# W_v centred between the steps of the first group's statistics with V taken piece by piece, the gating-weight sum in the Q prologue, the selection of Q five pairs later

## The chip, the cores and the metric

The kernel runs on the 8 cores of one Trainium2 chip, and each core computes the output of 1024 of the 8192 tokens. A core has five engines with queues of their own: TensorE (PE; its weight loads are PEld), VectorE (DVE), ScalarE (ACT), GpSimd (POOL) and SyncE (SP). The metric is device microseconds of the slowest core.

## What is computed

One transformer layer: x + attention(layernorm(x)), and on that y + ffn(layernorm(y)). The attention has 16 query heads of 128 on 4 key heads, causal, over 4096 tokens; the feed-forward part has a base network and two of eight low-rank experts for each token. The change touches only the layernorm in front of the attention, K, V and Q, the order of work in the attention, and one constant for the choice of experts:

```
def _layernorm(x, axis=-1, eps=1e-5):
    m = jnp.mean(x, axis=axis, keepdims=True)
    v = jnp.var(x, axis=axis, keepdims=True)
    return (x - m) / jnp.sqrt(v + eps)
...
        q = (x @ wq + bq).reshape(B, S, H, D)
        k = (x @ wk + bk).reshape(B, S, HKV, D)
        v = (x @ wv + bv).reshape(B, S, HKV, D)
        scores = jnp.einsum('bqhgd,bkhd->bhgqk', q, k) * scale
        ...
        weights = jax.nn.softmax(scores, axis=-1)
        out = jnp.einsum('bhgqk,bkhd->bqhgd', weights, v)
...
        logits = x @ Wg.T
```

## The kernel before

**K and V.** A core needs K and V of all 4096 tokens of its sequence. They are taken in 8 groups of 512 tokens (`for j in range(NCK)`). The layernorm isn't applied to x ahead of the products. Instead W_k and W_v are centred: the column sums over the 2048 input channels, divided by 2048, are taken off (`centre`, L312 to L322), so that the mean of x drops out, and K and V are scaled by 1/std afterwards (`k_out`, L412; `v_mm`, L450). `centre` makes 16 matmuls with a matrix of ones into one PSUM bank, in four parts that each wait for their quarter of the weight, and then four VectorE instructions over 2048 columns each.

**Statistics.** `squares` (ScalarE, a quarter of x at a time) and `sums` (TensorE) add up x and x squared of a group. `moments` (L352) makes mean and mean square of them by two f32 products (L356, L357), and from these 1/std on ScalarE and VectorE in turn: Square, subtraction (L366), Ln, Exp. For the core's own two groups it also writes the two rows that `own_ln` needs (L373, L375). `turn_row` (L385) brings 1/std of these two groups into the layout by tokens that V needs, with four tiny products (L387) and a VectorE copy (L391). `k_norm` (L425) takes the squared key norms, for a bound on the scores.

**Order at the start.** Each engine has one queue in the order of the code, and a wait holds up all that is behind it. The order is written out by hand: W_k centred; the sum of the gating weights `wgt` (L474, 32 small products and one VectorE instruction, waiting for the last of the constants that SyncE loads); K of group 0 in four quarters, each with its squares and sums; moments; the four `k_out`; W_v centred; `turn_row`; `k_norm`; then V of group 0 in four passes of 128 tokens each. In group 0 `sums` and `squares` of group 1 stand between the V passes. GpSimd's queue loads W_k, x of group 0, W_v, x of group 1, each in quarters of 512 KB, and then three whole groups.

**Q prologue.** The projections of the first two heads run ahead of the attention (from L1075 on): `q_mm` (TensorE), `q_evac` and `q_norm` for each half of 512 queries.

**Attention.** Each of the 16 heads has 18 pairs of key tiles (`for j in range(NPR)`). At each j `scores` of pair j is issued (TensorE; exp on ScalarE), `outputs` of pair j - 3, and parts of the projection of head h + 2: its second half runs at j = 12 to 15 into the bank in which `q_norm` of its first half (j = 10) put the norms, so it waits for their maximum (L622, VectorE). `q_select` makes the queries of the mixed tiles of head h + 1 with six VectorE instructions (L653, L658); the first pair of head h + 1 waits for them.

**The end** (output projection, second layernorm, feed-forward part) isn't touched.

Of the kernel before, what the change touches and what calls it, by code (L numbers as in the profile page):

```python
# [12 lines left out]
AF = mybir.ActivationFunctionType  # L13
# [3 lines left out]
HID = 2048  # L17
# [85 lines left out]
def build_program():  # L103
# [61 lines left out]
    with es:  # L165
# [146 lines left out]
        def centre(w, toks, bank, key, free=()):  # L312
            for p in range(4):
# [3 lines left out]
                    for hc in range(4 * p, 4 * p + 4)], waits=[toks[p], ('dC1', d_c1), *free], inc='pe')  # L317
            for p in range(4):
                wv3 = w[:, p * 2048:(p + 1) * 2048].rearrange('p (c n) -> p c n', c=4)
                ctr_ve[(key, p)] = P.g('vector', [(lambda wv3: (lambda e: e.scalar_tensor_tensor(  # L320
                    wv3, bank[:, 0:512].rearrange('p (o n) -> p o n', o=1).to_broadcast([128, 4, 512]),
                    -1.0 / HID, wv3, op0=ALU.mult, op1=ALU.add)))(wv3)], waits=[('pe', pe)], inc='ve')  # L322
# [29 lines left out]
        def moments(j):  # L352
# [32 lines left out]
        def turn_row(j):  # L385

            pe = P.g('tensor', [(lambda t: (lambda e: e.matmul(  # L387
                mn_b[:, t:t + 1], rs_t[j % 2][0:1, t * 128:(t + 1) * 128], onf_sb[0:1, 0:1],
                start=True, stop=True, skip_group_check=True)))(t) for t in range(4)],
                waits=[('sc', rs_sc[j]), ('ve', ap_ve[(j, 'rb')])], inc='pe')  # L390
            tok_ld[j] = ('ve', P.g('vector', [lambda e: e.tensor_copy(rtok[j % 2], mn_b[:, 0:4])],  # L391
# [44 lines left out]
        def v_mm(j, sub):  # L436
            n = j * 4 + sub
            wts = [x_tok[j][3]]
            if n >= 2:
                wts.append(('ve', vev_ve[((n - 2) // 4, (n - 2) % 4)]))  # L440
            ms = [(lambda hc: (lambda e: e.matmul(  # L441
# [3 lines left out]
                for hc in range(NCH)]  # L445
            for p in range(4 if n == 0 else 1):
                part = ms[4 * p:4 * p + 4] if n == 0 else ms
                v_pe[j] = P.g('tensor', part, waits=wts + ([('ve', ctr_ve[('v', p)])] if n == 0 else []), inc='pe')
# [4 lines left out]
                waits=[('pe', v_pe[j]), tok_ld[j], ('dCon', d_consts)], inc='ve')  # L453
# [36 lines left out]
        for j in range(NCK):  # L490
            nxt = j + 1 < NCK
            if j:
                kpe = []
                for kv in range(NKV):
                    kpe.append(k_mm(j, kv))
                    if kv == 0:
                        moments(j)
# [1097 lines left out]
```

How the kernel before makes its waits and increments, by code:

```python
        def run(e, dst=dst, src=src, s=s):  # L75
            e.dma_start(out=dst, in_=src, allow_slow_non_contiguous=slow).then_inc(s, 16)
# [3 lines left out]
    def wait(self, eng, sem, v):  # L80
        if not v:
            return
        s = self.sems[sem]
        self.streams[eng].append(lambda e, s=s, v=v: e.wait_ge(s, v))
# [6 lines left out]
        def run(e, builders=tuple(builders), ws=ws, inc=inc, incn=incn):  # L91
            for sname, v in ws:
                e.wait_ge(sems[sname], v)
            last = None
            for f in builders:
                last = f(e)
            if inc is not None:
                last.then_inc(sems[inc], incn)
# [1368 lines left out]
        @blk.sync  # L1467
        def _(e):
            for f in P.streams['sync']:
                f(e)
            for i in range(NSTG):
                e.wait_ge(sems[f'oS{i}'], n_out[i])
```

## Time and profile before

| | us |
|---|---|
| median of 3 runs | 2484.03 |
| lowest and highest | 2432.39 and 2571.07 |
| profiled execution | 2433.44 |
| its span, slowest core (core 4) | 2431.9 |
| spans of the 8 cores | 2424.2 to 2431.9 |
| TensorE busy | 2328.4 (96%) |
| VectorE busy | 822.8 (34%) |
| ScalarE busy | 622.3 (26%) |

The profile shows one execution on its slowest core. Times in it count from the span's start. Matmuls are pipelined, so the durations of neighbours overlap: the pace is read from the starts. A wait is named by the engine and line that waited and the engine and line that ended it.

### The profile page before, as it was taken

How to read it: one execution, taken by the hardware profiler on the slowest of the kernel's cores; microseconds unless marked ns; L12 is line 12 of the kernel's file. 1: busy time of each engine (PE TensorE's matmuls, PEld its weight loads, DVE VectorE, ACT ScalarE, POOL GpSimd, SP SyncE). 2: the span in 40 equal slices, each digit the busy share in tenths (PEclk: the TensorE clock that was granted, in tenths of full speed). 3: DMA queues.
4: the chain of work that ended last, by engine and by line, in shares of the span. 5: the costliest groups of instructions: out<-in, count | busy, mean ns of one | idle time of the engine just before them, and what ended most of it. 6: DMA issues, size and time to landing. Idle time of an engine off the chain costs nothing.

```text
span 2431.9 us, 31999 instructions; the slowest of 8 cores (2424.2 to 2431.9 us)
## 1 busy us (share of the span) xinstructions
PE 2328.4 (96%) x11139; PEld 1017.0 (42%) x11364; DVE 822.8 (34%) x1505; ACT 622.3 (26%) x788; POOL 78.2 (3%) x148
## 2 busy tenths in 40 slices
PE   5799999999998999999999999999999999999999
PEld 2344433333333434444444444444444444444444
DVE  1532245555554245332333323111333333333111
ACT  1444437777777332111111110000111111110000
POOL 1000000000000000000000000000000000000000
PEclk9899999999999999999999999999999999999999
DMA  9624111111235770234432345777124432244862
GB/s 159 100 36 70 18 23 23 18 18 18 53 62 87 167 176 18 55 62 83 83 60 45 62 78 100 166 161 181 29 55 83 82 62 50 54 79 74 193 154 88
DMA packets 57285, 193.46 MB, mean 80 GB/s; under 512 B 10246, under 2 KB 14854, under 8 KB 48940
## 3 DMA queue, kind: packets, MB, share of 16 engines
q0 software_dynamic: 23808, 139.99, 32.9%
q1 hardware_dynamic: 33324, 51.40, 6.8%
q8 instruction: 99, 1.62, 0.3%
q14 instruction: 54, 0.44, 0.1%
HBM read 306.18 MB, written 25.18 MB: 136 GB/s over the span
## 4 chain that ended last, share of the span: by engine, by line
PE 87%; DVE 4%; DMA 3%; issue 3%; ACT 2%; SPq 1%; another core or an unknown queue 1%; DVEq 0%; ACTq 0%
PE pq L1224 31%; PE pq L1386 15%; PE pq L441 5%; PE pq L404 5%; PE pq L1251 4%; PE pq L1236 4%; PE pq L1302 4%; PE pq L685 4%; PE pq L852 4%; PE pq L590 4%; PE pq L733 4%; PE pq L751 1%; ACT wc_p L698 1%; DMA dw_ev<-xo_oc 1%; DVE wc_qv L658 1%
## 5 line engine op out<-in xcount | busy, mean ns | idle before, releaser
L1224 PE MATMUL pq<-dv_xln,dw_wsl 128*128 128x512 bf16 x3513 | 804.7, 379 | 4.3 <-ACT ds_s L1269 0.3
L1224 PEld LDWEIGHTS pq<-dv_xln,dw_wsl 128*128 128x128 bf16 x3584 | 350.2, 98 | 424.5 <-issue 3.7
L1386 PE MATMUL pq<-dx_x2s,dw_wsl 128*128 128x512 bf16 x1754 | 388.4, 379 | 5.3 <-DVE dx_stg L1404 1.9
L698 ACT ACTIVATE wc_p<-pq,gl_nb 128x1024 bf16<-128x1024 f32 (+4 forms) x288 | 290.7, 1040 | 92.0 <-PE pq L685 79.8
L1269 ACT ACTIVATE ds_s<-pq 128x512 bf16<-128x512 f32 x112 | 66.9, 597 | 937.4 <-PE pq L1251 882.6
L1286 DVE TENSOR_TENSOR ds_x<-ds_s,pq 128x512 bf16<-128x512 bf16 x108 | 74.3, 688 | 650.8 <-PE pq L1251 615.0
L1386 PEld LDWEIGHTS pq<-dx_x2s,dw_wsl 128*128 128x128 bf16 x1792 | 174.9, 98 | 216.0 <-issue 6.0
L733 PE MATMUL pq<-wc_p,pp_V 128*128 128x512 bf16 (+3 forms) x563 | 158.7, 362 | 0.6
L1404 DVE TENSOR_TENSOR dx_stg<-pq,dx_stg 128x512 f32<-128x512 f32 x64 | 41.6, 686 | 333.0 <-PE pq L1386 153.0
L590 PE MATMUL pq<-pp_xlnown,wc_wq 128*128 128x512 bf16 x499 | 130.5, 380 | 13.6 <-DVE gl_qmx L622 12.9
L1236 PE MATMUL pq<-dp_c,dw_wsl 128*128 128x512 bf16 x438 | 131.1, 379 | 2.2 <-DVE dp_d L1050 1.7
L1251 PE MATMUL pq<-dp_d,dw_wsl 128*128 128x512 bf16 x440 | 131.3, 379 | 1.6 <-DVE xg_x L1277 1.0
L1302 PE MATMUL pq<-ds_x,dw_wsl 128*128 128x512 bf16 x424 | 126.8, 379 | 0.4
L1262 ACT ACTIVATE ds_s<-pq 128x512 bf16<-128x512 f32 x112 | 66.4, 593 | 195.0 <-PE pq L1236 194.9
L852 PE MATMUL pq<-pp_acat,wo_w 128*128 128x512 bf16 x500 | 113.1, 379 | 2.9 <-DVE dw_ev L863 1.8
L685 PE MATMUL pq<-wc_q,pp_K 128*128 128x512 bf16 (+3 forms) x372 | 103.1, 358 | 4.6 <-ACT wc_rl L804 1.2
L441 PE MATMUL pq<-wkv_wv,wa_xr 128*128 128x512 bf16 x373 | 85.5, 379 | 0.9 <-issue 0.5
L404 PE MATMUL pq<-wa_xr,wkv_wk 128*128 128x512 bf16 x375 | 84.4, 379 | 0.5
L733 PEld LDWEIGHTS pq<-wc_p,pp_V 128*128 128x128 bf16 x576 | 55.7, 98 | 64.1 <-issue 2.0
L590 PEld LDWEIGHTS pq<-pp_xlnown,wc_wq 128*128 128x128 bf16 x512 | 49.2, 98 | 72.7 <-issue 19.9
L852 PEld LDWEIGHTS pq<-pp_acat,wo_w 128*128 128x128 bf16 x512 | 48.7, 98 | 65.5 <-issue 9.6
L1277 DVE TENSOR_TENSOR ds_x<-ds_s,pq 128x512 bf16<-128x512 bf16 x108 | 73.1, 677 | 6.5 <-PE pq L1236 6.5
(176 smaller groups left out, 1678.5 us busy)
## 6 DMA issues: line engine op xcount, KB each, us to landing
dw_wsl<-w_h POOLq DMA_DIRECT2D x56, 1216.0 KB, 9.4
dw_wsl<-w2b_h POOLq DMA_DIRECT2D x16, 960.0 KB, 9.9
dw_wsl<-w2a_h POOLq DMA_DIRECT2D x16, 896.0 KB, 8.4
wa_xr<-x_tiles POOLq DMA_DIRECT2D x6, 2048.0 KB, 40.6
wc_wq<-wq_h POOLq DMA_DIRECT2D x16, 512.0 KB, 5.4
dw_ev<-xo_oc SPq DMA_DIRECT2D x32, 256.0 KB, 6.1
wo_w<-wo_h POOLq DMA_DIRECT2D x16, 512.0 KB, 14.5
xres_d<-dw_ev SPq DMA_DIRECT2D x32, 256.0 KB, 5.5
```

The costliest lines, as they stand in the source:

```text
L404: return P.g('tensor', [(lambda hc: (lambda e: e.matmul(c_k[kv][:, 0:CK], wk_sb[:, hc * 512 + kv * 128: hc * 512 + (kv + 1) * 128], x_view ...
L441: ms = [(lambda hc: (lambda e: e.matmul(c_v[sub % 2][:, 0:512], x_view(j)[:, hc, sub * 128:(sub + 1) * 128], wv_sb[:, hc * 512:(hc + 1) * ...
L590: (lambda hc=hc: (lambda e: e.matmul(bank[:, 0:512], wq_sb[g % 2][:, hc * 128:(hc + 1) * 128], xlnown[:, hc * TOWN + half * 512: hc * TOWN ...
L685: return lambda e: e.matmul(b_s[r][:, off:off + n], K_sb[:, kv * S + kt * 128: kv * S + (kt + 1) * 128], mov, start=True, stop=True, skip_ ...
L698: lambda e: e.activation(out=ps[:, lo:hi], in_=b_s[r][:, lo:hi], func=AF.Exp, bias=nb[h % 2]),
L733: return lambda e: e.matmul(bank[:, q0:q0 + cols], V_sb[:, kt * 512 + kv * 128: kt * 512 + (kv + 1) * 128], ps[:, off:off + cols], start=f ...
L852: (lambda h: (lambda e: e.matmul(o_bank[m][:, 0:TD], wo_t[oc][:, h * 128:(h + 1) * 128], acat[:, half * NH * TD + h * TD: half * NH * TD + ...
L1224: ms = [(lambda hc, bank=bank, wo_=wo_: (lambda e: e.matmul(bank[:, 0:TD], w[:, wo_ + hc * 128: wo_ + (hc + 1) * 128], xln2[tt][:, hc * TD ...
L1236: done[n] = P.g('tensor', [(lambda eh, bank=bank, bo_=bo_, cc=cc: (lambda e: e.matmul(bank[:, 0:TD], w[:, bo_ + eh * 128: bo_ + (eh + 1) * ...
L1251: return [(lambda eh: (lambda e: e.matmul(bank[:, 0:TD], w[:, bo_ + eh * 128: bo_ + (eh + 1) * 128], dd[:, eh * TD:(eh + 1) * TD], start=F ...
L1302: return P.g('tensor', [(lambda eh: (lambda e: e.matmul(pb[4 + 2 * k + eh][:, 0:TD], w[:, OA2 + eh * 128: OA2 + (eh + 1) * 128], x2buf(n, ...
L1386: ms.append((lambda j=j, t=t: (lambda e: e.matmul(banks[t][:, 0:TD], w[:, j * 128:(j + 1) * 128], x2s[:, j * 2 * TD + t * TD: j * 2 * TD + ...
```

## The change

`centre` is taken apart into `col_sums` (the matmuls) and `centre` (one quarter on VectorE), `turn_row` into the products and `turned` (the copy), `v_mm` into the matmuls (from any piece to any other) and `v_out` (the evacuation). `moments` takes a function `put` that is called twice between its steps. With these the order at the start becomes: W_k centred; K of group 0 with squares and sums; column sums of W_v; a ScalarE copy of them into `rs_t[1]`; moments with the first two quarters of W_v centred between its steps; the first two V chunks in four pieces, with `turn_row` and the last two quarters of W_v between them; then the `k_out` with the first two `v_out` among them, and the last two V passes with the rest of the sums and squares of group 1. The last sums of group 1 now stand behind its first K pass.

The gating-weight sum becomes `gate_sums`, is written into another bank (`st_b`), and is called in the Q prologue behind `q_evac(0, 1)`; the first projection into that bank, `q_mm(1, 1)`, waits for it. `q_select(h + 1)` moves from j = 8 to j = 13.

```diff
-        def moments(j):
+        def moments(j, put=(lambda i: None)):
...
             s = P.g('scalar', [lambda e: e.activation(out=rs, in_=mn_b[:, 0:CK], func=AF.Square)],
                     waits=wts, inc='sc')
+            put(0)
             v = P.g('vector', [lambda e: e.scalar_tensor_tensor(
                 rs, st_b[:, 0:CK], EPS, rs, op0=ALU.add, op1=ALU.subtract)], waits=[('sc', s)], inc='ve')
+            put(1)
...
-        sw_pe = P.g('tensor', [
-            (lambda hc: (lambda e: e.matmul(pb[5][0:32, 0:1], wgt_sb[:, hc * 32:(hc + 1) * 32], ocf_sb,
-                                            start=(hc == 0), stop=(hc == NCH - 1), skip_group_check=True)))(hc)
-            for hc in range(NCH)
-        ], waits=[('dCon', d_consts)], inc='pe')
...
         for p in range(4):
             squares(0, p)
             kpe = [k_mm(0, kv, 4 * p, 4 * p + 4) for kv in range(NKV)]
             sums(0, p)
-        moments(0)
+        tot = col_sums(wv_sb, wv_tok, c_v[1])
+        wvs = P.g('scalar', [lambda e: e.activation(out=rs_t[1], in_=c_v[1][:, 0:512], func=AF.Copy)],
+                  waits=[tot], inc='sc')
+        moments(0, lambda i: centre(wv_sb, i, rs_t[1], ('sc', wvs), 'v'))
+        for sub in range(2):
+            v_mm(0, sub, 0, 4)
+        trn = turn_row(0)
+        squares(1, 0)
+        for p in range(1, 4):
+            if p >= 2:
+                centre(wv_sb, p, rs_t[1], ('sc', wvs), 'v')
+            if p == 2:
+                turned(0, trn)
+            vpe = [v_mm(0, sub, 4 * p, 4 * p + 4) for sub in range(2)]
         for kv in range(NKV):
             k_out(0, kv, kpe[kv])
-        centre(wv_sb, wv_tok, c_v[1], 'v', [('ve', sw_ve)])
-        turn_row(0)
+            if kv < 2:
+                v_out(0, kv, vpe[kv])
+        sums(1, 0)
+        squares(1, 1)
+        v_out(0, 2, v_mm(0, 2))
+        sums(1, 1)
         k_norm(0)
-        for j in range(NCK):
+        squares(1, 2)
+        v_out(0, 3, v_mm(0, 3))
+        sums(1, 2)
+        squares(1, 3)
+        for j in range(1, NCK):
...
                 kpe.append(k_mm(j, kv))
                 if kv == 0:
+                    if j == 1:
+                        sums(1, 3)
                     moments(j)
...
+        def gate_sums():
+
+            pe = P.g('tensor', [
+                (lambda hc: (lambda e: e.matmul(st_b[0:32, 8:9], wgt_sb[:, hc * 32:(hc + 1) * 32], ocf_sb,
+                                                start=(hc == 0), stop=(hc == NCH - 1), skip_group_check=True)))(hc)
+                for hc in range(NCH)
+            ], waits=[('dCon', d_consts), ('ve', km_done)], inc='pe')
+            return P.g('vector', [lambda e: e.tensor_scalar_mul(nsw[0:32, 0:1], st_b[0:32, 8:9], -1.0)],
+                       waits=[('pe', pe), ('ve', z_ve)], inc='ve')
...
         q_evac(0, 1)
+        q_first[(1, 1)] = gate_sums()
         q_mm(1, 0, 0, NCH)
...
-                if h + 1 < NH and j == 8:
+                if h + 1 < NH and j == 13:
                     q_select(h + 1)
```

## Rows read from the trace of the kernel before

**Rows 1.** The page: span, and busy time by engine.
```profile
span 2431.9 us, 31999 instructions; the slowest of 8 cores (2424.2 to 2431.9 us)
...
PE 2328.4 (96%) x11139; PEld 1017.0 (42%) x11364; DVE 822.8 (34%) x1505; ACT 622.3 (26%) x788; POOL 78.2 (3%) x148
```

**Rows 2.** Waits of TensorE, whole span: who <- whom: us in total, times, longest.
```profile
PE pq L590 <- DVE gl_qmx L622: 12.9, 14, 1.0
PE pq L474 <- DMA gl_bo<-bo_h: 12.1, 1, 12.1
PE pq L430 <- DVE gl_rtok L391: 10.2, 1, 10.2
PE pq L685 <- ACT wc_p L698: 9.8, 16, 1.5
```

**Rows 3.** Timeline to 55 us: start, us, engine line op tiles [idle before <-releaser].
```profile
22.91 8.88 DVE L320 SCALAR_TENSOR_TENSOR wkv_wk<-pq,wkv_wk 128x2048 bf16<-128x2048 f32 x4 [22.91 <-PE pq L314]
25.70 1.28 ACT L331 ACT_TABLE_LOAD   x1 [25.70 <-DMA pp_xlnown<-x_tiles]
...
34.91 1.84 PE L474 MATMUL pq<-gl_ocf,gl_wgt 128*32 128x1 f32 x32 [12.11 <-DMA gl_bo<-bo_h]
...
42.90 3.63 PE L404 MATMUL pq<-pp_xlnown,wkv_wk 128*128 128x512 bf16 x16
...
47.01 3.63 PE L404 MATMUL pq<-pp_xlnown,wkv_wk 128*128 128x512 bf16 x15
```

**Rows 4.** Timeline of GpSimd: issue of the last quarter of W_v.
```profile
8.29 0.63 POOL L76 DMA_DIRECT2D wkv_wv<-wv_h  x1
```

**Rows 5.** DMA issues about then: queue, count, KB each, median us to landing.
```profile
wkv_wv<-wv_h POOLq DMA_DIRECT2D x1, 512.0 KB, 42.3
```

**Rows 6.** Timeline from 55 us: first group, moments to squares.
```profile
56.35 1.10 PE L356 MATMUL pq<-gl_stA,gl_selm 128*128 128x512 f32 x2 [1.06 <-DVE gl_stA L354]
...
58.40 0.60 ACT L364 ACTIVATE wa_rs<-pq 128x512 f32<-128x512 f32 x1 [9.25 <-PE pq L357]
59.10 0.69 DVE L366 SCALAR_TENSOR_TENSOR wa_rs<-pq,wa_rs 128x512 f32<-128x512 f32 x1 [3.00 <-ACT wa_rs L364]
...
61.34 0.69 DVE L373 SCALAR_TENSOR_TENSOR pp_V<-pq,wa_rs 128x512 bf16<-128x512 f32 x1 [1.55 <-ACT wa_rs L369]
...
62.51 1.02 PE L387 MATMUL pq<-gl_onf,wa_rs 1*128 1x1 f32 x8 [0.75 <-DVE pp_V L375]
63.12 0.69 ACT L416 ACTIVATE pp_K<-pq,gl_bk 128x512 bf16<-128x512 f32 x1 [1.88 <-DVE pq L412]
...
68.55 1.89 ACT L331 ACTIVATE wa_sqr<-pp_xlnown 128x2048 bf16<-128x2048 bf16 x1
```

**Rows 7.** Timeline at 96 us: moment products of group 1.
```profile
96.27 1.02 PE L356 MATMUL pq<-gl_stA,gl_selm 128*128 128x512 f32 x2
```

**Rows 8.** Windows: us, PE PEld DVE ACT POOL busy (x), PEclk (granted clock), DMA share, GB/s.
```profile
63.60:73.70 10.10, 0.00 (x0) 0.00 (x0) 10.01 (x7) 6.25 (x9) 0.00 (x0) 0.56 0.99 157
```

**Rows 9.** Timeline of one attention head, pairs 8 to 14.
```profile
490.49 0.59 PE L685 MATMUL pq<-wc_qv,pp_K 128*128 128x512 bf16 x2 [0.53 <-ACT wc_p L698]
...
492.90 0.87 DVE L653 TENSOR_SCALAR wc_qv<-wc_q,gl_vsel 128x512 bf16<-128x512 bf16 x3
...
493.20 0.38 PE L618 MATMUL pq<-wc_csq,gl_onb 128*128 128x512 bf16 x1
...
495.86 0.68 DVE L622 TENSOR_REDUCE gl_qmx<-pq 128x1 f32<-128x512 f32 x1
...
496.69 0.81 PE L590 MATMUL pq<-pp_xlnown,wc_wq 128*128 128x512 bf16 x3 [0.95 <-DVE gl_qmx L622]
...
504.01 0.75 DVE L603 TENSOR_SCALAR wc_q<-pq,gl_bq 128x512 bf16<-128x512 f32 x1 [4.50 <-PE pq L590]
```

**Rows 10.** Timeline of the Q prologue.
```profile
335.57 0.59 PE L618 MATMUL pq<-wc_csq,gl_onb 128*128 128x512 bf16 x1 [3.21 <-DVE wc_csq L612]
```

**Rows 11.** Timeline of TensorE in a late head.
```profile
747.30 0.80 PE L685 MATMUL pq<-wc_qv,pp_K 128*128 128x512 bf16 x2 [1.46 <-ACT wc_p L698]
```

More of the change, by code:

```diff
@@ L310, in load_w, with col_sums @@
                                          src[:, p * 2048:(p + 1) * 2048], sem=f'd{tag}{p}')) for p in range(4)]
-        def centre(w, toks, bank, key, free=()):
+        def col_sums(w, toks, bank):
             for p in range(4):
@@ L316, in centre @@
                     start=(hc == 0), stop=(hc == NCH - 1), skip_group_check=True)))(hc)
[L317 to L322, printed above, removed]
+                    for hc in range(4 * p, 4 * p + 4)], waits=[toks[p], ('dC1', d_c1)], inc='pe')
+            return ('pe', pe)
+        def centre(w, p, total, tok, key):
+            wv3 = w[:, p * 2048:(p + 1) * 2048].rearrange('p (c n) -> p c n', c=4)
+            ctr_ve[(key, p)] = P.g('vector', [lambda e: e.scalar_tensor_tensor(
+                wv3, total.rearrange('p (o n) -> p o n', o=1).to_broadcast([128, 4, 512]),
+                -1.0 / HID, wv3, op0=ALU.mult, op1=ALU.add)], waits=[tok], inc='ve')
         def sq_slot():
@@ L444, in v_mm, with v_out @@
                 start=(hc == 0), stop=(hc == NCH - 1), skip_group_check=True)))(hc)
[L445 to L448, printed above, removed]
+                for hc in range(lo, hi)], waits=wts, inc='pe')
+            return v_pe[j]
+        def v_out(j, sub, pe):
             ci = j * 4 + sub
@@ L452, in v_mm @@
                 op0=ALU.mult, op1=ALU.add)],
-                waits=[('pe', v_pe[j]), tok_ld[j], ('dCon', d_consts)], inc='ve')
+                waits=[('pe', pe), tok_ld[j], ('dCon', d_consts)], inc='ve')
         def own_ln(j, p):
@@ new lines, in build_program @@
+        sums(1, 0)
+        squares(1, 1)
+        v_out(0, 2, v_mm(0, 2))
+        sums(1, 1)
+        k_norm(0)
+        squares(1, 2)
[3 more added lines that the diff above has]
+        for j in range(1, NCK):
+            nxt = j + 1 < NCK
+            kpe = []
+            for kv in range(NKV):
+                kpe.append(k_mm(j, kv))
+                if kv == 0:
+                    if j == 1:
+                        sums(1, 3)
+                    moments(j)
+                if kv == 1 and nxt:
+                    squares(j + 1, 0)
+                if kv >= 1:
+                    k_out(j, kv - 1, kpe[kv - 1])
+                if j == 1 and kv == 2:
+                    turned(1, turn_row(1))
+                if j <= 2:
+                    own_ln(j - 1, kv)
+            k_out(j, NKV - 1, kpe[NKV - 1])
@@ L509, in build_program @@
             for sub in range(4):
-                v_mm(j, sub)
+                v_out(j, sub, v_mm(j, sub))
                 if nxt:
                     sums(j + 1, sub)
-                if sub == 1 and j:
+                if sub == 1:
                     k_norm(j)
```

35 lines of the change are left out of this document (10 added, 25 removed).

## The prediction

> **What bounds the kernel now.** I read the page first. TensorE is busy for 96% of the slowest core's span of 2431.9 us [rows 1], so a change can only give time where TensorE stands still or runs at its lower clock. The second view was the list of waits of TensorE over the whole span. The change goes for three of its lines [rows 2]: the matmuls of the query projection (L590) waited 12.9 us in 14 waits for a row maximum on VectorE (L622), the gating-weight sums (L474) waited 12.1 us for a small constant, and the key norms (L430) waited 10.2 us for a copy on VectorE (L391). The fourth line there, the scores (L685) waiting 9.8 us for ScalarE, is no target. The third view was the timeline of the first 97 us, for what lies around the second and third wait; the fourth was the timeline of one attention head, for the first.
>
> **The gating-weight sum at the start.** It stands in front of the first K matmuls in TensorE's queue and waits for all constants: it starts at 34.91 after 12.11 us of idling [rows 3]. What the K matmuls themselves need is there much earlier. The first quarter of x has landed when ScalarE wakes at 25.70. The first quarter of W_k is centred at about 25.2, because four centrings take 8.88 us from 22.91, 2.2 each; the last is done at 31.8 [rows 3]. So after the change K starts at about 25.9 and not at 36.75 (34.91 + 1.84). No transfer is added or moved, in SyncE's queue nor in GpSimd's; the wait for the constants (over at 34.9) now stands first in front of the moment products of group 0, which come far later.
>
> How long K then takes comes from the same rows. The first pass with its sums took 42.90 - 36.75 = 6.2 us, since TensorE came out of a pause at its lower clock; a later pass with its sums takes 47.01 - 42.90 = 4.1 [rows 3]. So a restart costs 2.1 us. K ends at 25.9 + 6.2 + 3 x 4.1 = 44.4. The input could stop that: the four quarters of x and the four of W_v come one after another through GpSimd's queue, the first at 25.7 and the last at 8.29 + 42.3 = 50.6 [rows 4, 5], so 3.6 us apart, and the fourth quarter of x is there at about 36.4 (an estimate from these two). Its pass begins at 40.2, later than that, so x doesn't hold it.
>
> **W_v is what comes late next.** Before, its column sums ran after the statistics and found all four quarters landed. Now they stand in front of the moments of the first group in TensorE's queue, and the fourth quarter lands at 50.6. So TensorE finishes three quarters, waits, and behind this wait stand the moments and everything that follows from them. Some 6 us of the 10.8 won at the start go here. With 0.3 for the hand-over and 0.9 for four matmuls (3.63 for 16, [rows 3]) the sums end at 51.8.
>
> **The centring of W_v.** Before, it ran as one block on VectorE, as long as that of W_k, with TensorE idle beside it for 10.2 us [rows 2]. Now two of the four pieces lie between the steps of the statistics. From the sums (51.8): the ScalarE copy out of PSUM 0.6 (nearest row L364, 0.60; 1.28 more if the new function needs a table load such as the one in front of the first Square [rows 3], which I leave to the range), piece 0 until 54.8. Meanwhile the two moment products take 56.35 to 58.40, 2.05, so Square starts at 53.9 and the subtraction 0.7 later, but VectorE is free only at 54.8. Then piece 1 runs until 57.6, beside Ln and Exp, which alone need 61.34 - 59.10 = 2.2 after the subtraction [rows 6]; the cost of putting it there is 0.6. The row for the tokens (L387) follows 1.2 after L373 starts, at 58.8, and takes 1.0 [rows 6]. Pieces 2 and 3 are centred by 63.1; each is followed by eight V matmuls of 1.8 us together, which fit under the next centring. The first V chunk is complete at 64.2, the second at 65.0.
>
> **The new stall behind it.** VectorE's queue now holds K chunk, V chunk, K chunk, V chunk. The second K chunk is scaled at 65.0 to 65.6, and ScalarE needs 5.43 / 4 = 1.36 for each of three more chunks and 1.89 for the squares queued behind them [rows 6]: those squares are ready at 71.7. TensorE is done with the third V pass at 69.1, so it waits 2.7 us there. Then come sums, key norms and the last V pass with sums (0.6 + 0.5 + 4.1), K of group 1 with the sums that now stand behind it (4.1), and 1.06 of waiting for the copy of the statistics, as in the first group [rows 6]: the moment products of group 1 start at 82.1. Before they start at 96.27 [rows 7]. With the clock high throughout, the first part gives 14.2 us.
>
> **The clock.** It does not stay high. In the pause from 63.6 to 73.7 the granted clock is 0.56 on average, near the lower of the two levels (1.2 GHz) [rows 8]. In a late head two score matmuls after a pause of 1.46 us take 0.80, where two after a pause of 0.53 take 0.59 [rows 9, 11]. The new W_v stage has pauses of about 1 and 2.7 us with only 0.9 us of matmuls between them, and two more, of 1 and 2 us, behind the moments; so it is closer to the first two of these rows than to the single pause of 1.06 at L356, after which the moments came at full pace [rows 6]. Upper price: the last column sums and the moment products at half rate, 0.9 + 1.9, and one restart of 2.1 for the V pieces, 4.9; lower price nothing. Since the moment products may be reached by the restart already, I take 4.5. The first part then gives 14.2 - 4.5 = 9.7. The stall of 2.7 us in front of the sums of group 1 could make it fall once more; I don't count that, because there the matmuls before and after are whole passes.
>
> The Trainium skill, "TensorE: Matmul & The Clock Gate", section "HAM oscillation — how this bites in real kernels", speaks against the new order: bursts of matmuls with waits for data between them start at the low rate again each time. Rows 8, 10 and 11 agree with it. [...]
>
> **The sum moved into the Q prologue.** It now lies between two query passes, with nothing to hide it: 32 products, 1.84 us where they ran at the low clock [rows 3], at least half of that at the high one. I take 1.3. The later wait for the squared queries, 3.21 us [rows 10], depends on the VectorE chain behind it, which moves by the same amount.
>
> **The selection of Q five pairs later.** At j = 8 six VectorE instructions run from 492.90 to 495.86. The norm of the new query half ends on TensorE at about 493.6, but its maximum stands behind the selection and starts at 495.86, and TensorE waits 0.95 for it [rows 9]. Without the selection in front the maximum is done near 494.3, while TensorE asks for it at 495.74: the whole wait goes. At j = 13 VectorE is idle for 4.50 before 504.01 [rows 9], and 2.96 of selection fit. Its result is asked for only by the next head's first pair, behind the last four pairs of this one. All 14 waits are alike (12.9 / 14 = 0.92), so I take 12.3 of 12.9; bounds 0 and 12.9.
>
> **The sum.** -9.7 - 12.3 + 1.3 = -20.7 us. On the profiled execution: span 2431.9 - 20.7 = 2411.2, and 1.5 around it (2433.4 - 2431.9) gives 2412.7, rounded 2413. That execution lies by the fastest of the runs shown (2432.39); their median of 2484.03 is 2% above it. The forecast is for an execution like the profiled one.
>
> **Rivals.** (1) The clock stays high through the W_v stage: the pauses are single and under 3 us. For it speaks L356 after its pause of 1.06 [rows 6]; against it rows 8 and 11. It gives 2433.4 - 14.2 - 12.3 + 1.3 = 2408.2.
> (2) The clock falls twice, also in the new 2.7 us stall. For it speaks the prologue: after the pause of 3.21 us one norm product takes 0.59, and 0.38 in a head [rows 9, 10]; against it, whole passes lie on both sides. Another restart of 2.1 goes: 2433.4 - 7.6 - 12.3 + 1.3 = 2414.8. [...]
> (3) The wait of the query matmuls only changes its name: with VectorE out of the way TensorE asks for the next scores 0.9 earlier and meets ScalarE, for which it already waits 9.8 us elsewhere [rows 2]. Against it, these waits come 16 times, once a head, and the one in the head shown stands before the ninth pair, at 490.49 [rows 9], not where the wait goes. It gives 2433.4 - 9.7 + 1.3 = 2425.0.
> (4) Slower: the selection at j = 13 pushes the evacuation of the second query half (L603, 504.01) and with it the norm at the next head. It decides once the selection starts over 1.5 us later than the idle time allows (4.50 - 2.96), and costs TensorE every further microsecond in 14 heads; beyond some 1.5 us a head (20.7 / 14) the kernel is slower than before, 2434 or more. Nothing in the trace queues there.
>
> **Chances.** The forecast 0.45, rival 1 0.2, rival 2 0.2, rival 3 0.12, rival 4 0.03. The first three cases and the bounds of the moved sum (0.9 to 1.84) and of the clock span 2407 to 2417; W_v may land a microsecond or two off, which counts in full. I give 2405 to 2421, which leaves out rivals 3 and 4. All cases but part of the fourth lie within 2% of the time before (48.7 us), about what a measurement of this kernel can tell from no change: faster 0.03, same 0.95, slower 0.02.
>
> **What would show it.** Right: the first K matmul near 26, the last column sum of W_v waiting for its transfer near 51, the moment products of group 1 between 82 and 89, no line L590 <- L622 left, about 30 products of 1 to 2 us in the prologue. Wrong: K still waiting after 30; the last W_v quarter landing after 53; a wait of L685 on ScalarE or of L618 on VectorE that has grown by several microseconds in the heads; the V pieces at full pace right after the pause (rival 1).

## The result and the profile after

The changed kernel takes 2404.72 us (2404.59, 2404.72 and 2405.80), against 2432.39 and 2433.33 before in the same comparison: a ratio of 0.9886, with a 95% interval from 0.9857 to 0.9914. It is faster, by 1.1%, so within the 2% that count as no change. One execution of 2708.18 us, in which one die ran at a lower clock, is left out, as such executions are below. The forecast was 2413 and its range began at 2405, so the middle one of the three times lies just under it. The profiled execution took 2404.59 us, and its slowest core is now core 3.

The page after, for [rows 1]: TensorE is listed as busy for 13 us more in a shorter span, but 225 of its products have no record in the trace of before (11139 against 11364 weight loads), so these two can't be subtracted.

```profile
span 2403.0 us, 32226 instructions; the slowest of 8 cores (2397.0 to 2403.0 us)
...
PE 2341.4 (97%) x11364; PEld 1017.2 (42%) x11364; DVE 824.7 (34%) x1505; ACT 622.5 (26%) x789; POOL 78.3 (3%) x148
```

The waits of TensorE over the whole span, for [rows 2] (who <- whom: us in total, times, longest):

```profile
...
PE pq L720 <- ACT wc_p L733: 9.8, 16, 1.5
...
PE pq L346 <- ACT wa_sqr L333: 4.1, 2, 3.0
PE pq L314 <- DMA wkv_wv<-wv_h: 3.9, 2, 2.3
PE pq L411 <- DVE wkv_wk L322: 2.6, 1, 2.6
...
PE pq L392 <- ACT wa_sqr L333: 2.0, 1, 2.0
```

All three waits that the change went for are gone. The scores' wait for ScalarE, now L720, is the same 9.8 in 16, so nothing of the query wait was handed to it (rival 3). New at the start are the wait of the first K product for the centring of W_k (L411, 2.6), which is what is left of the wait for the constants, and behind it the waits for W_v (L314), for the squares in front of the sums (3.0 of the 4.1 of L346) and of the token row's products (L392, 2.0); a further one, of 0.90, is in the timeline alone. The timeline of TensorE on core 3 shows them in place (start, us, engine line op tiles [idle before <-releaser]). Its lines answer to [rows 3, 6, 7]:

```profile
25.33 5.97 PE L411 MATMUL pq<-pp_xlnown,wkv_wk 128*128 128x512 bf16 x16 [2.56 <-DVE wkv_wk L322]
...
48.39 1.02 PE L314 MATMUL pq<-wkv_wv,gl_onb 128*128 128x512 bf16 x4 [2.28 <-DMA wkv_wv<-wv_h]
51.05 1.86 PE L314 MATMUL pq<-wkv_wv,gl_onb 128*128 128x512 bf16 x4 [1.64 <-DMA wkv_wv<-wv_h]
...
56.15 1.89 PE L450 MATMUL pq<-wkv_wv,pp_xlnown 128*128 128x512 bf16 x8 [0.90 <-DVE wkv_wv L322]
60.01 1.07 PE L392 MATMUL pq<-gl_onf,wa_rs 1*128 1x1 f32 x8 [1.98 <-ACT wa_sqr L333]
...
75.08 0.61 PE L346 MATMUL pq<-pp_xlnown,gl_onb 128*32 128x512 bf16 x2 [3.02 <-ACT wa_sqr L333]
...
76.48 4.31 PE L450 MATMUL pq<-wkv_wv,pp_xlnown 128*128 128x512 bf16 x16
...
86.51 1.10 PE L359 MATMUL pq<-gl_stA,gl_selm 128*128 128x512 f32 x2 [1.06 <-DVE gl_stA L357]
```

The windows of the same stretch (busy time of PE, PEld, DVE, ACT, POOL; then the granted clock) answer to [rows 8]. At three places, behind the waits for W_v, behind the 1.98 us in front of the token row and in the 3.02 us in front of the sums, the clock is at 0.50, its lower level:

```profile
51.00:52.70 1.70, 1.65 (x4) 0.77 (x5) 0.00 (x0) 0.00 (x0) 0.00 (x0) 0.50 1.14 170
...
61.00:63.00 2.00, 2.00 (x6) 0.74 (x6) 2.00 (x3) 0.00 (x0) 0.00 (x0) 0.50 1.07 164
...
75.00:76.40 1.40, 1.32 (x12) 0.35 (x12) 0.00 (x0) 0.00 (x0) 0.00 (x0) 0.50 1.25 222
76.40:80.70 4.30, 4.30 (x20) 1.65 (x16) 0.69 (x1) 3.71 (x2) 0.00 (x0) 0.82 0.97 152
```

**Where the time went.** Both slowest cores can be cut at the same places: the first moment product of group 1, the first score, the first product of the output projection, the first and last of the feed-forward part. Two of these cuts of after, in the timeline of TensorE (L720 scores, L887 output projection):

```profile
327.46 1.27 PE L720 MATMUL pq<-wc_q,pp_K 128*128 128x512 bf16 x4
...
757.33 1.04 PE L887 MATMUL pq<-pp_acat,wo_w 128*128 128x512 bf16 x4
```

and the same two of before:

```profile
335.94 1.27 PE L685 MATMUL pq<-wc_q,pp_K 128*128 128x512 bf16 x4
...
784.25 1.03 PE L852 MATMUL pq<-pp_acat,wo_w 128*128 128x512 bf16 x4 [0.16 <-issue]
```

| stretch, us | before, core 4 | after, core 3 | change | forecast |
|---|---|---|---|---|
| start, to the moments of group 1 | 96.3 | 86.5 | -9.8 | -9.7 |
| from there to the first score | 239.7 | 241.0 | +1.3 | +1.3 |
| attention, to the output projection | 448.3 | 429.9 | -18.4 | -12.3 |
| from there to the feed-forward part | 148.4 | 146.6 | -1.9 | 0 |
| feed-forward part | 1494.5 | 1494.4 | -0.1 | 0 |
| sum | | | -28.9 | -20.7 |

The changes are taken before rounding. The start and the prologue came out at the forecast's numbers on these two cores. Nearly the whole miss of 8.2 us is in the attention (6.1) and in a stretch that the change doesn't touch (1.9): there the eight cores differ from 144.3 to 148.4 before and from 144.3 to 147.4 after, and core 4 before had the longest. That is the spread of cores and no gain.

### The profile page after: what moved, and what is told of

It reads as the page before. It is cut to its first block, busy times and chain, and to the rows that moved or that the text cites. A ratio compares the mean times of both kernels' runs of the same rounds, so it can differ in the third digit from the quotient of the medians.

```text
span 2403.0 us, 32226 instructions; the slowest of 8 cores (2397.0 to 2403.0 us)
## 1 busy us (share of the span) xinstructions
PE 2341.4 (97%) x11364; PEld 1017.2 (42%) x11364; DVE 824.7 (34%) x1505; ACT 622.5 (26%) x789; POOL 78.3 (3%) x148
## 4 chain that ended last, share of the span: by engine, by line
PE 90%; DMA 4%; ACT 2%; issue 2%; DVE 1%; POOL 0%; DVEq 0%; ACTq 0%; SPq 0%; POOLq 0%
PE pq L1259 32%; PE pq L1421 15%; PE pq L720 5%; PE pq L450 5%; PE pq L768 4%; PE pq L411 4%; PE pq L1286 4%; PE pq L1271 4%; PE pq L1337 4%; PE pq L887 4%; PE pq L625 4%; DMA wkv_wv<-wv_h 2%; PE pq L786 2%; ACT wc_p L733 1%; PE pq L1075 1%
## 5 line engine op out<-in xcount | busy, mean ns | idle before, releaser
L733 ACT ACTIVATE wc_p<-pq,gl_nb 128x1024 bf16<-128x1024 f32 (+4 forms) x288 | 290.6, 1040 | 74.0 <-PE pq L720 63.7
L887 PE MATMUL pq<-pp_acat,wo_w 128*128 128x512 bf16 x512 | 114.6, 379 | 1.9 <-DVE dw_ev L898 1.8
L720 PE MATMUL pq<-wc_q,pp_K 128*128 128x512 bf16 (+3 forms) x384 | 105.7, 358 | 2.3 <-ACT wc_rl L839 1.2
L411 PE MATMUL pq<-wa_xr,wkv_wk 128*128 128x512 bf16 x384 | 84.9, 379 | 0.0
L887 PEld LDWEIGHTS pq<-pp_acat,wo_w 128*128 128x128 bf16 x512 | 48.7, 98 | 65.5 <-issue 9.6
## 6 DMA issues: line engine op xcount, KB each, us to landing
dw_wsl<-w_h POOLq DMA_DIRECT2D x56, 1216.0 KB, 10.2
wo_w<-wo_h POOLq DMA_DIRECT2D x16, 512.0 KB, 14.6
```

The lines of the kernel that those rows point to most:

```text
L411: return P.g('tensor', [(lambda hc: (lambda e: e.matmul(c_k[kv][:, 0:CK], wk_sb[:, hc * 512 + kv * 128: hc * 512 + (kv + 1) * 128], x_view ...
L720: return lambda e: e.matmul(b_s[r][:, off:off + n], K_sb[:, kv * S + kt * 128: kv * S + (kt + 1) * 128], mov, start=True, stop=True, skip_ ...
L733: lambda e: e.activation(out=ps[:, lo:hi], in_=b_s[r][:, lo:hi], func=AF.Exp, bias=nb[h % 2]),
L887: (lambda h: (lambda e: e.matmul(o_bank[m][:, 0:TD], wo_t[oc][:, h * 128:(h + 1) * 128], acat[:, half * NH * TD + h * TD: half * NH * TD + ...
```

## Experiments

Each is measured against runs of the kernel before on the same chip, whose median is 2432.7 to 2433.6 us in each series. "Start", "prologue" (first Q product to first score) and "attention" are the stretches of the table, given over all eight cores of one profiled execution. For the two ends: before 94.7 to 98.5, 18.1 and 447.9 to 448.4; after 84.2 to 86.8, 19.3 and 429.8 to 431.5.

**The three parts alone.** First the selection alone:

```
-                if h + 1 < NH and j == 8:
+                if h + 1 < NH and j == 13:
```

> The kernel before with the selection at j = 13 and nothing else. Theory: the whole surplus of the attention part is the selection's. From the first score product to the first output projection 448 becomes about 430 us (18.6 less), because a listed wait of 0.95 costs 1.11 from start to start (the matmul ahead of it still shows 0.16 of its end) and ten exponentials no longer come 0.27 late; total about 18 us under the kernel before, near 2415. Rival: the selection gives only the 12.9 us of the list, and the other 6 come from the shifted start or the clock: attention part 435, total near 2420.

Ratio 0.9937 [0.9917, 0.9957], 2416.32 to 2417.96 us. Start and prologue are as before, attention is 431.5 to 432.0: 16.4 us shorter in the mean of the cores, where the forecast had 12.3 and could not pass 12.9. That is most of the surplus, as the theory has it, and not all of it. The late exponentials stayed: those that ScalarE starts late and that its list puts down to a V product, 8 to 10 on a core.

The gating-weight sum alone, moved into the Q prologue as in the change:

```
-        sw_pe = P.g('tensor', [ ... 32 products ... ], waits=[('dCon', d_consts)], inc='pe')
...
+        q_first[(1, 1)] = gate_sums()
```

> The kernel before with the gating-weight sum in the Q prologue and nothing else. Theory A (parts hinder each other): K starts near 25.5 and ends near 44, the moments don't wait for W_v as they stand in front of its column sums, so nearly all of the 11 us at the start stays: moment products of group 1 near 85 to 87 instead of 94.7 to 98.5, prologue 1.3 longer, total 9 to 10 us under the kernel before; then the new order of W_v and V would have brought next to nothing by itself. Theory B (parts add up): the gate sum alone brings little, since W_v's transfer at 50.6 holds the rest, and the order of W_v is needed: moment products of group 1 later than 90, total under 5 us less.

Ratio 0.996 [0.9944, 0.9976], 2421.8 to 2424.56 us: theory A. Start 84.4 to 87.3: all of the gain that the full change has there. The old wait still stands in it, in one piece (timeline of TensorE, core 4):

```profile
64.37 0.62 PE L430 MATMUL pq<-wa_sqr,gl_onb 128*32 128x512 bf16 x4 [10.23 <-DVE gl_rtok L391]
...
87.27 1.02 PE L356 MATMUL pq<-gl_stA,gl_selm 128*128 128x512 f32 x2
```

The new order of W_v and V alone, with the gating sum back at the start and the selection at j = 8 (against the changed kernel):

```
+        sw_pe = P.g('tensor', [ ... 32 products ... ], waits=[('dCon', d_consts)], inc='pe')
...
-        q_first[(1, 1)] = gate_sums()
+        q_first[(1, 1)] = km_done
...
-                if h + 1 < NH and j == 13:
+                if h + 1 < NH and j == 8:
```

> The changed kernel with the gating-weight sum back in front of K and the selection back at j = 8: the new order of W_v and V alone. Theory A: W_v has landed when its sums are asked for, so no wait for its transfer; the stall of 10.2 us goes and comes back in part as the stall in front of the sums of group 1 (about 2.7) and as later moments; moment products of group 1 5 to 8 us sooner than before (88 to 92), prologue and attention as before, total 5 to 8 us less. Theory B (W_v's transfer isn't what limits the changed kernel): it brings the same here as in the changed kernel beside the gate sum, that is at most 1 us.

Ratio 0.9981 [0.997, 0.9992], 2426.49 to 2430.35 us. Start 90.7 to 93.5, 4 us less than before, which is short of theory A and more than theory B allows; prologue 18.1; attention 447.4 to 447.7.

So the two parts of the start are worth 10.3 and 3.9 us alone and 10.9 together, in the mean of the cores. Beside the moved sum, the large rewrite of W_v and V is worth 0.6 at the start, which the spread of one kernel's starts covers. The profile after says why: it exchanges one wait of 10.2 us for four of 3.9 (in two), 0.9, 2.0 and 3.0, which is 9.8 us. The clock is low behind either (0.63 from 64 to 72 us in the kernel with the sum alone).

**The changed kernel with its first part taken out, or with the sum back at the start.** These two close the set. Gating sum and selection, W_v and V in the old order (against the kernel with the sum alone):

```
-                if h + 1 < NH and j == 8:
+                if h + 1 < NH and j == 13:
```

> The kernel before with the gating-weight sum in the Q prologue and the selection at pair 13, and with W_v's centring and V in their old order: the changed kernel without its first part. Theory A (the new order of W_v and V adds nothing beside the other two; terms add up): first moment product of group 1 at 84 to 87 us as in the changed kernel, prologue 19.4 us, attention 429.5 to 431.5 us, time 2404 to 2406 us. Theory B (the late exponentials of the kernel before, one in about every second head with 1.1 to 2.1 us on ScalarE, go away only with the new order of W_v and V, as the runs so far have it): start the same, attention 431.4 to 432.5 us, 7 to 10 such waits on each core, time 2406 to 2407.5 us.

Ratio 0.9893 [0.987, 0.9917], 2407.93 and 2408.11 us. Start 83.5 to 87.3, as expected; attention 432.3 to 432.8 with eight late exponentials on a core: theory B, a little above its numbers.

New order and selection, gating sum at the start, which is the kernel with the new order alone and this line:

```
-                if h + 1 < NH and j == 8:
+                if h + 1 < NH and j == 13:
```

> The changed kernel with the gating-weight sum back at the start, ahead of the first squares. Theory A (the gating-weight sum at the start costs about 6 us there, which the new order of W_v alone does not give back; terms add up): first moment product of group 1 at 90.5 to 93.5 us, prologue 18.1 us, time 2409 to 2412 us. Theory B (the time of the start depends on W_v's transfer alone): 84 to 87 us and 2403 to 2405 us. For the late exponentials: if they go with the order of W_v and V, attention is 429.5 to 431 us and none is seen; if not, 431.4 to 432.5 us.

Ratio 0.9903 [0.9883, 0.9922], 2409.4 to 2410.7 us. Start 90.2 to 92.5: theory A. On its slowest core the sum waits for the constants as in [rows 3], and everything is 6 us later than after:

```profile
35.21 1.84 PE L484 MATMUL pq<-gl_ocf,gl_wgt 128*32 128x1 f32 x32 [12.30 <-DMA gl_bo<-bo_h]
...
92.55 1.10 PE L359 MATMUL pq<-gl_stA,gl_selm 128*128 128x512 f32 x2 [1.06 <-DVE gl_stA L357]
```

Its attention is 430.5 to 430.9 with 0 to 2 late exponentials. Up to here all kernels with the old order of W_v have 8 to 10 late exponentials on a core, and all with the new one 0 to 2.

**One ScalarE operation more.** The start ends some 240 us ahead of the attention, so the order there is an unlikely cause. But the new order brings one ScalarE instruction more, the copy of the column sums (788 to 789 in the pages). So the kernel with gating sum and selection alone got one short copy at the start, whose output nobody reads:

```
+        P.g('scalar', [lambda e: e.activation(out=rs_t[1][:, 0:128], in_=onb_sb, func=AF.Copy)],
+            waits=[('dC1', d_c1)], inc='sc')
         centre(wv_sb, wv_tok, c_v[1], 'v')
```

> The kernel of the run with the gating-weight sum and the selection alone (W_v and V in their old order), with one short copy more on ScalarE at the start, whose output is overwritten unread. The kernels with the new order of W_v and V have one ScalarE operation more than those with the old one (789 against 788), the copy of the column sums. Theory A (the late exponential of about every second head goes by where the exponentials stand in ScalarE's instruction stream, so one instruction more at the start is enough): 0 to 2 exponentials in the attention held behind a V product, attention 430 to 431.5 us, time about 2405 us. Theory B (it goes by the order of W_v and V on TensorE or by the data's timing): 7 to 10 such waits on each core and 432.3 to 432.9 us as in that run, time about 2407 us.

2404.99 us, in one execution; attention 430.3 to 430.6 on all cores, 0 or 1 late exponentials: theory A. That is the time of the changed kernel without its rewrite of W_v, and 2.1 us less attention than without the copy. The changed kernel with the same copy in front of its own:

```
+        xc = P.g('scalar', [lambda e: e.activation(out=rs_t[1][:, 0:128], in_=onb_sb, func=AF.Copy)],
+            waits=[('dC1', d_c1)], inc='sc')
         wvs = P.g('scalar', [lambda e: e.activation(out=rs_t[1], in_=c_v[1][:, 0:512], func=AF.Copy)],
-                  waits=[tot], inc='sc')
+                  waits=[tot, ('sc', xc)], inc='sc')
```

> The changed kernel with one further short copy on ScalarE at the start (two more than the kernel before), whose output is overwritten unread. Theory A (the place in ScalarE's instruction stream decides): the late exponentials can come back or stay away, or move to another pair; attention anywhere from 429.8 to 433 us, and the exponentials' idle differs from the changed kernel's. Theory B (the new order of W_v and V decides): attention 429.8 to 431.5 us and 0 to 1 such waits, as in the changed kernel.

2408.95 us, in one execution; attention 431.8 to 432.8, about 2 us longer than after: theory A. Only 0 or 1 exponentials on a core are late behind a V product now; the stop has moved. The timeline of ScalarE at the same point of a head on core 3, first gating sum and selection (788 operations: the stop in front of the third exponential, 0.16 idle):

```profile
476.95 0.20 ACT L641 ACTIVATE gl_qmx<-gl_qmx 128x1 f32<-128x1 f32 x1
477.09 2.12 ACT L701 ACTIVATE wc_p<-pq,gl_nb 128x1024 bf16<-128x1024 f32 x2
479.37 3.12 ACT L701 ACTIVATE wc_p<-pq,gl_nb 128x1024 bf16<-128x1024 f32 x3 [0.16 <-PE pq L736]
```

the same with one copy (789: five in a row),

```profile
474.25 0.20 ACT L643 ACTIVATE gl_qmx<-gl_qmx 128x1 f32<-128x1 f32 x1
474.39 5.26 ACT L703 ACTIVATE wc_p<-pq,gl_nb 128x1024 bf16<-128x1024 f32 x5
```

and the changed kernel with a copy (790: in front of the first), with its waits in the attention below:

```profile
472.42 0.20 ACT L675 ACTIVATE gl_qmx<-gl_qmx 128x1 f32<-128x1 f32 x1
472.84 5.26 ACT L735 ACTIVATE wc_p<-pq,gl_nb 128x1024 bf16<-128x1024 f32 x5 [0.22 <-issue]
```

```profile
PE pq L722 <- ACT wc_p L735: 11.8, 16, 1.5
ACT wc_p L735 <- issue: 1.5, 7, 0.2
```

The first exponential of the five is the one that TensorE waits for in each head, so there its delay is listed: 11.8 us where after has 9.8. With 788 operations the stop hits the third; TensorE's next scores then start 0.71 after the V products ahead of them (479.92 to 480.63), where with 789 it is 0.44 (477.22 to 477.66). That loses 0.27 in such a head, and the list of TensorE's waits shows none of it (9.8 too). The list puts the stop with 788 down to a V product, but that is not its cause: with 789 the same exponential starts at 476.40, ahead of the end of that product (476.08 + 0.43).

The traces tell more. Number the records of ScalarE from 0, its waits for semaphores (which the timeline leaves out) among them. In the attention of all four kernels with 788 operations (before, the selection alone, the gating sum alone, both) a stop lies right in front of the records 443, 571, 699 and so on to 1211, always 128 apart, on every one of the eight cores; with 790 it lies in front of the same seven. From the start of the record ahead to theirs it takes 0.33 to 0.35 us, where the same place of the head between takes 0.06. A head has 64 records, so that is every second head. With 789 these numbers fall on the second of the five exponentials, which has to wait for the first one anyway. So the stop goes by the place in ScalarE's own stream, not by what W_v or V do. What ScalarE does in it, no row names ("issue" is time without a wait that the profile shows).

**The clock at the start.** The changed kernel with 33 unread products on TensorE in its pauses:

```
+        def fill(bank, n, waits=()):
+            P.g('tensor', [ ... n products of onb_sb with wk_sb into bank ... ], waits=waits)
...
-        tot = col_sums(wv_sb, wv_tok, c_v[1])
+        tot = col_sums(wv_sb, wv_tok, c_v[1], (0, 0, 9, 8))
...
+        fill(st_b, 5, [('sc', rs_sc[0])])
         trn = turn_row(0)
...
         v_out(0, 2, v_mm(0, 2))
+        fill(mn_b, 11, [tok_ld[0]])
         sums(1, 1)
```

> The changed kernel with 33 more matmuls that nobody reads, put where TensorE waits: 9 and 8 between the last quarters of W_v's column sums, 5 in front of the products of the token row, 11 in front of the second sums of group 1. Theory (the pauses lower the clock and that costs 2 to 4.5 us at the start): the granted clock stays at 1.00 from 45 to 80 us, and the moment products of group 1 start near 82 to 83 on every core, where the changed kernel has 84.2 to 86.8; total 2 to 4 less. Rival (the pauses cost only themselves): same start times within 0.5, or later by the time of the added matmuls (up to 2).

Ratio 0.9879 [0.9862, 0.9896], 2401.95 to 2405.36 us, which alone does not tell it from the changed kernel; the starts do. Start 82.0 to 83.5: 82.6 in the mean against 85.2, as the theory has it. The windows of core 3 at the first two of the three places above stand at full clock, as does every core from 33 to 322 us:

```profile
51.00:52.70 1.70, 1.70 (x8) 0.84 (x7) 0.00 (x0) 0.60 (x1) 0.00 (x0) 1.00 1.21 182
61.00:63.00 2.00, 2.00 (x11) 0.92 (x10) 2.00 (x2) 0.00 (x0) 0.00 (x0) 1.00 1.13 193
```

So the low clock cost 4.0 us on core 3 (86.5 to 82.5) and 2.6 in the mean. The number of one core is rough: the kernel with the selection at j = 10, below, has the start of the changed kernel and shows 83.6 to 88.6 for it.

**Another order for W_v.** The changed kernel with the moment products ahead of W_v's column sums:

```
+        moments(0)
         tot = col_sums(wv_sb, wv_tok, c_v[1])
...
-        moments(0, lambda i: centre(wv_sb, i, rs_t[1], ('sc', wvs), 'v'))
+        for p in range(4):
+            centre(wv_sb, p, rs_t[1], ('sc', wvs), 'v')
+            vpe = [v_mm(0, sub, 4 * p, 4 * p + 4) for sub in range(2)]
```

> The changed kernel, with the moment products of group 0 and the eviction of K put ahead of W_v's column sums, and the centring pieces, V's pieces, and the squares and sums of group 1 woven together behind them. In the changed kernel W_v's column sums wait for the transfer of W_v at 48.4 and 51.1 us and hold everything behind them on TensorE until the first moment product of group 1 at 84.2 to 86.8 us. Theory A (what holds the start is TensorE waiting in program order, at 0.50 of the clock in places): the moment chain of group 0 runs beside the transfer, first moment product of group 1 at 77 to 80 us, time 2396 to 2400 us. Theory B (W_v's transfer and the work behind it hold the start, and the moment chain was hidden beside them): first moment product of group 1 at 84 to 87 us and 2404 to 2406 us. Theory C (a new stop of TensorE for V's centred pieces or for the evictions, with a lower clock behind it): above 87 us and above 2406 us.

Ratio 0.9878 [0.9859, 0.9897], 2403.19 to 2405.35 us. Start 80.7 to 82.1 on seven cores but 85.0 on core 6, which ends last; neither theory A's 77 to 80 nor B. What holds it is what theory C names, at a smaller price: W_v no longer holds the moments, but V waits for its pieces, and on core 6 the V passes behind both waits run at 0.50 (8 products in 3.57 us), on the other seven only those behind the first:

```profile
56.36 6.05 PE L450 MATMUL pq<-wkv_wv,pp_xlnown 128*128 128x512 bf16 x16 [3.65 <-DVE wkv_wv L322]
...
65.91 3.57 PE L450 MATMUL pq<-wkv_wv,pp_xlnown 128*128 128x512 bf16 x8 [3.16 <-DVE wkv_wv L322]
```

So that kernel got products to fill these two waits:

```
+        fill(c_v[0], 16)
         for p in range(4):
+            if p == 2:
+                fill(st_b, 13, [('sc', rs_sc[0])])
             centre(wv_sb, p, rs_t[1], ('sc', wvs), 'v')
```

> The kernel with the moment products ahead of W_v's column sums, with 29 unread products more on TensorE in its two waits for the centring pieces (3.65 and 3.16 us on the slowest core), so that the clock has no pause to fall behind. Theory A (the granted clock of 0.50 to 0.60 behind those waits is what kept that kernel's slowest core late, its first moment product of group 1 at 85.0 us against 80.7 on the fastest): all cores at 78 to 80.5 us, clock 0.99 or more from 52 us on, time 2399 to 2402 us. Theory B (the pieces or the transfer set the order and the clock costs nothing there): 81 to 85 us and 2403 to 2405 us.

Ratio 0.987 [0.9853, 0.9888], 2400.87 to 2401.54 us: 3.7 us below the changed kernel in the medians and the fastest of all, though the intervals of the two ratios overlap, with the start at 79.7 to 81.6 on every core: theory A. Its attention, 431.2 to 431.7, is 1 us longer than without the fill. The granted clock shows where: on all eight cores it is at 0.50 once more in a late head, between 715 and 722 us, and without the fill on core 6 alone. The run below has such a stretch on four cores, with 431.5 to 431.6, and none on the other four, with 429.9 to 430.5. Why it comes on one core and not on another isn't settled.

**How late the selection must be.** The changed kernel with:

```
-                if h + 1 < NH and j == 13:
+                if h + 1 < NH and j == 10:
```

> The changed kernel with the selection of Q at pair 10 in place of pair 13, which is behind the row maximum of the second half of Q in VectorE's queue and with room ahead of the head that reads it. Theory A (what cost the time before was the six operations of the selection standing ahead of the squares and the maximum in VectorE's queue; where behind them they stand is free): score to first output projection product 430 to 432 us on each core, time 2404 to 2406 us. Theory B (five pairs are needed; at pair 10 the operations stand ahead of the eviction of the second half of Q at pair 15, or of an addition for the outputs, and hold TensorE): attention 435 us or more, time 2410 us or more.

Ratio 0.9887 [0.9868, 0.9907], 2405.93 to 2407.51 us, at the upper end of theory A and above it; attention 429.9 to 431.6: theory A, as at j = 13. In VectorE's timeline the maximum (L657) now stands in front of the six operations, and 4.24 us are still free ahead of the next evacuation (L638):

```profile
478.32 0.69 DVE L657 TENSOR_REDUCE gl_qmx<-pq 128x1 f32<-128x512 f32 x1 [0.43 <-PE pq L653]
478.93 0.87 DVE L688 TENSOR_SCALAR wc_qv<-wc_q,gl_vsel 128x512 bf16<-128x512 bf16 x3
479.91 2.08 DVE L693 SCALAR_TENSOR_TENSOR wc_qv<-wc_q,gl_vsel,wc_qv 128x512 bf16<-128x512 bf16 x3
...
487.54 0.75 DVE L638 TENSOR_SCALAR wc_q<-pq,gl_bq 128x512 bf16<-128x512 f32 x1 [4.24 <-PE pq L625]
```

What helped was the order behind the maximum, not the distance. Rival 4 was far off.

## Why the prediction was wrong

**The step that failed is the price of the query wait**: "so I take 12.3 of 12.9; bounds 0 and 12.9". The mechanism was right, since the wait is gone and no other took its place; but the sum of the idle that the profile lists is not the most that a removed wait can return. The timeline of TensorE before, at one of the 14, leads up to the product of [rows 9] at 496.69:

```profile
494.71 0.59 PE L733 MATMUL pq<-wc_p,pp_V 128*128 128x512 bf16 x2
495.15 0.59 PE L685 MATMUL pq<-wc_qv,pp_K 128*128 128x512 bf16 x2
```

and after, at the same place:

```profile
480.65 0.59 PE L768 MATMUL pq<-wc_p,pp_V 128*128 128x512 bf16 x2
481.08 0.59 PE L720 MATMUL pq<-wc_qv,pp_K 128*128 128x512 bf16 x2
481.51 0.81 PE L625 MATMUL pq<-pp_xlnown,wc_wq 128*128 128x512 bf16 x3
```

In unbroken work the next pair of products starts 0.43 after the one before, 0.16 ahead of its listed end of 0.59. The prediction let TensorE ask for the maximum at 495.74, which is that listed end; it could have gone on at 495.58. Before a wait the next pair doesn't start 0.43 on: 496.69 - 495.15 = 1.54, which is 1.11 more than 0.43, while the list says 0.95. So each wait cost 0.16 more than listed, 14 x 0.16 = 2.2, and 12.9 becomes 15.1. Laid side by side product by product, core 3 of before and of after (both with every record) give 14.95 at these 14 places. The runs with the gating sum, with and without the selection, give 447.5 - 432.6 = 14.9. The Trainium skill's page "Perfetto Trace Analysis", section "Tensor Engine Instruction (MATMUL, LD_WEIGHTS)", says that a product's bar runs from the reading of its operand to an estimated end. These rows agree: neighbouring bars overlap by 0.16, and idle counted between bars leaves that out.

**What the forecast put at nothing** is, first, the stop of ScalarE in every second head, some 2.1 us (432.6 to 430.5 with one copy more, and 2.1 at eight places in the same comparison product by product). It was in the trace of before: its exponentials list 8 to 10 waits behind a V product (L733) on each core, 1.4 to 2.2 us in sum. No part of the change touches it on purpose; it went with the 789th instruction. While the query wait stands it costs nothing: in the kernel with the new order alone, where it is gone too, the list gives that wait 14.6 to 14.8 us on the eight cores, against 12.6 to 12.9 before, and the attention stays at 447.5. So the selection is worth 14.9 with the stop in both kernels and 16.8 (447.5 to 430.8, before rounding) with the stop in neither.

Second, the clock in a late head. Before, all eight cores have a stretch at 0.50 between 745 and 754 us; its score products, 0.80 long, are [rows 11], which the prediction read for the price of a low clock only. After, core 5 alone has one, and its attention is the longest, 431.5. First the windows of the slowest core before, with the granted clock behind the five engines; then the line of after that answers to [rows 11]: the same pause of 1.46, and the products at full pace.

```profile
747.60:751.00 3.40, 3.40 (x13) 1.01 (x12) 2.23 (x6) 2.38 (x3) 0.00 (x0) 0.51 1.09 173
```

```profile
722.43 0.59 PE L720 MATMUL pq<-wc_qv,pp_K 128*128 128x512 bf16 x2 [1.46 <-ACT wc_p L733]
```

On core 3 1.6 us come back there, and 0.6 are lost to the low clock at the start of the attention. With 15.0 and 2.1 that makes 18.0 of the 18.3 by which the attention of core 3 is shorter; the last 0.3 is open. Nothing here shows why the clock fell there before: the runs with the selection alone and with the gating sum alone have no such stretch on any core, and this is why the selection alone has 16.4 and not 14.9.

Third, the stretch behind the attention, 1.9 us, is the spread of the cores. Of the 8.2 us the query wait makes 2.7, the stop 2.1, the clock and the rest of the attention 1.3, the spread 1.9. No single one of them would have taken the time out of the range.

**What held.** K starts at 25.33 (25.9 forecast). The last quarter of W_v is waited for until 51.05 (50.6 and 0.3 for the hand-over). The moments of group 1 start at 86.51, against 82.1 with a high clock plus 4.5 for its fall; with the pauses filled they start at 82.50 on the same core, so the path is right there. That the clock's 4.0 comes so near 4.5 is luck in part: the 4.5 was for one fall in the W_v stage, and core 3 has three stretches at 0.50 that cost 4.0 together, and 2.6 in the mean of the cores. The new stall in front of the sums is 3.02 (2.7; the working has two slips of 0.1, this one, where 71.7 - 69.1 is 2.6, and 40.2 for 40.3, and neither matters). The moved sum shows in the Q prologue as a line of its own (32 products, L562), and the wait behind it, [rows 10], kept its 3.21:

```profile
315.47 1.17 PE L562 MATMUL pq<-gl_ocf,gl_wgt 128*32 128x1 f32 x32
...
327.08 0.58 PE L653 MATMUL pq<-wc_csq,gl_onb 128*128 128x512 bf16 x1 [3.21 <-DVE wc_csq L647]
```

**The rivals.** 1 (clock high) is out on core 3, which sets the time, though core 4 of the same execution kept 1.00 until about 73 us. 2 was right in what it said, not in its time: the clock did fall again in the 3.02 us stall (0.50 at 75.00, and the V pass behind it 4.31 instead of 3.63); but all three falls together cost 4.0 on that core, less than the 4.5 set for the first alone. The Trainium skill's page "TensorE: Matmul & The Clock Gate", section "HAM oscillation — how this bites in real kernels", describes a kernel whose bursts of matmuls start at the low rate again behind every wait for data. Core 3 agrees with it at three places, at 0.50 each; core 4, at 1.00 behind waits of 1.72 and 1.85 us, does not. 3 and 4 are out.

**What the prediction did not ask** is what the rewrite of W_v is worth beside the moved sum. It counted the first part as one gain of 9.7 and had the answer in its own steps: "Some 6 us of the 10.8 won at the start go here". Worked out for each part alone, the steps could have shown that moving 32 products does nearly all of it.

## To carry to other kernels

The idle that a list gives for a wait of TensorE is no bound on what its removal returns. Where nothing else took the wait's place it returned more (15.0 for 12.9), so compare the distance from start to start, across the wait and in unbroken work of the same shape, and take the difference times the count. Where other waits moved up it returned less: the two waits of the start list 22.3, and the start became 10.9 shorter. When a change has several parts, price each alone as well: the two here that go for one stretch did not add up. And a difference of 0.1% between two kernels can come from the number of instructions on an engine alone, so a term of that size needs a run in which only that number changes, and a look at the granted clock of every core.

## What the hardware showed

ScalarE's stops are the surprise: one in front of every 128th record of its stream in the attention, seven of seven on every core, which delays the operation behind it by 0.27 to 0.28 us where it shows. With 788 instructions that is the third exponential of five in every second head, with 790 the first; with 789 the number falls on the second, and no stop shows. The stops cost about 2 us over 16 heads when TensorE has no other wait that takes them up, and nothing in the kernels in which the query wait does.

The granted clock was at 0.50 behind pauses of 1.64 to 3.02 us on core 3 at the start, and stayed at 1.00 behind pauses of 1.72 and 1.85 us on core 4 of the same execution. 29 to 33 products that nobody reads, put into such pauses, made the start 3.4 us shorter on the slowest core (85.0 to 81.6) and 4.0 on core 3 (86.5 to 82.5). One more stretch at 0.50 in a late head cost about 1 us of attention (431.5 to 431.6 on four cores of one execution, 429.9 to 430.5 on the other four).
